# Dispatch kernel: up biases folded into the weights, and the units of two blocks split as 128+48 and 64+112

## The chip, the cores and the metric

One core of one Trainium2 chip. The metric is the device time of one execution in microseconds; the kernel before was run three times, with a median of 302.93 us.

## The reference

For x of 4 x 512 tokens of 128 features:

```
x = x + cross_attention(layernorm(x), ctx)            # 16 heads, 77 context rows per batch
n = layernorm(x)                                      # no scale, no shift
scores = softmax(n @ gate_w.T)                        # 8 experts
idx = top-2 of (scores + gate_b);  w = scores[idx]
expert(n) = silu((n @ w1 + b1) * (n @ w3 + b3)) @ w2 + b2     # 176 hidden units
out = x + sum over the 2 chosen of w * expert_e(n) + shared_expert(n)
```

All of it is float32. silu(p) is computed as 0.5 * p * (1 + tanh(p/2)).

## The kernel before

Each engine has its instruction list written out by hand, and semaphores tie them together; nothing is reordered by a planner. Four kinds of work follow each other, and partly overlap.

**Attention**, 16 tiles of 128 tokens (loop index i). TensorE forms the logits of a tile from 12 products of 32 rows each (`logits`, line 959), VectorE takes the maximum and subtracts it (lines 605 to 613), ScalarE takes the exponential, TensorE turns the probabilities and weighs the values (`weigh`, line 991), VectorE normalises (lines 620 and 622). After four tiles a batch is projected, added to x, and normalised again (`ln2`, `shift2`, `normalise2`), and the normalised tile is copied into rows `xpa` and `xpb`.

**Routing** of a batch is threaded into later tiles: `router` on TensorE, the scores, the softmax and `choose` on VectorE with `break_ties` on GpSimd between them, ranks on TensorE, places on VectorE, and `send` on GpSimd, which scatters the 512 x 2 rows into buckets in HBM (`xs`) with eight indirect DMAs. In VectorE's list `lower_biases` stands in tiles 8, 10 and 12 ahead of `normalise(i - 2)`; it waits for ScalarE's `upper_biases` (line 487).

**Blocks.** `SEQ` lists 28 steps, each of two blocks of 128 tokens: 8 steps of the shared expert, then 20 routed pairs, whose rows SyncE loads back from the buckets into a ring of 7 (line 277) after reading their row numbers from a table (line 273). In one step TensorE turns two blocks (`turn_block`, line 1068), forms both up products, 352 columns wide (`up`: a bias product with float32r operands, line 1091, then the weights, line 1092), turns the hidden units (`turn_h`, four transpositions, line 1103) and forms the output (`down`: lines 1116 and 1117, 128 and 49 rows, for each of the two blocks). Its list for step j is `turn_block(j+1)`, `up(j)`, `turn_h(j-1)`, `down(j-2)`. `turn_block(j)` waits for `p_ready` of step j-2, since both write the same PSUM banks, and `up(j)` begins with a load of the two expert numbers into registers (line 1080). Between `up` and `turn_h` lie ScalarE's copy of u (line 505), VectorE's product p (line 773), ScalarE's tanh (line 517) and VectorE's `gate` (line 787). The turned hidden units are moved by ScalarE (line 511) and VectorE (line 779), half each. `move_y` (line 802) scales the result, and GpSimd scatters it (line 369).

**End.** SyncE reads the scattered results back, VectorE adds them, and the output is stored.

The weights, the staged biases and the buckets' filler are loaded by SyncE after the placing of the values (lines 250 to 257), the up weights at line 255.

Of the kernel before, what the change touches and what calls it, by code (L numbers as in the profile page):

```python
# [8 lines left out]
E, HID = 8, 176  # L9
P = 128  # L10
# [17 lines left out]
HB = HID - P  # L28
CH = 3 * UV
ROW = P + 4  # L30
# [23 lines left out]
C_EB = C_ON + P  # L54
# [13 lines left out]
def build(nc, x, ctx_t, w_q, w_kv, w_out, gate_wt, w_up, b_up, w2a, w2b, b2, vecs, consts, fill, out, xs, zs):  # L68
# [7 lines left out]
    with st:  # L76
# [14 lines left out]
        bias_rows = sb("bias_rows", P, f32r)  # L91
        stg = [sb(f"stg{i}", CH) for i in range(2)]
        w_up_sb = sb("w_up_sb", (E + 1) * UV)
        b_st = sb("b_st", (E + 1) * UV, f32r)
        w2a_sb, w2b_sb = sb("w2a_sb", (E + 1) * D), sb("w2b_sb", (E + 1) * D)
# [32 lines left out]
        h_sb = [sb(f"h_sb{i}", 2 * 2 * P) for i in range(2)]  # L128
# [8 lines left out]
        ht = [pt[1][:, i * S:(i + 1) * S] for i in range(2)]  # L137
# [27 lines left out]

        def two(ap):
            return ap.rearrange("p (k n) -> p k n", k=2)
# [6 lines left out]
        stg_in = [sem(f"stg_in{i}") for i in range(2)]  # L174
        pads, w_his, b_los, w2_half = sem("pads"), sem("w_his"), sem("b_los"), sem("w2_half")
# [33 lines left out]
        ht_ps_ready, hta_ready, htb_ready = sem("ht_ps_ready"), sem("hta_ready"), sem("htb_ready")  # L209
# [5 lines left out]
        N_STG = 3  # L215
        QUERY_SLOTS = [2, 5, 9]
        BIAS_SLOTS = [8, 10, 12]
# [4 lines left out]
        def _(sp):  # L222
# [16 lines left out]
            def stage(k):  # L239
                if k == 2:  # L240
                    sp.wait_ge(b_los, 1)
                sp.dma_start(stg[k % 2][0:33, :], b_up[:, k * CH:(k + 1) * CH]).then_inc(stg_in[k % 2], 16)

# [25 lines left out]
            for s in range(NSB):  # L269
                k = s % RING  # L270
                if s >= RING:
                    sp.wait_ge(z_done[k], 32 * (s // RING))
                _, rows = nc.values_load_multi_w_load_instructions(
                    tab[0:1, NBLK + 2 * s:NBLK + 2 * s + 2], [SP_ENGINE], min_val=0, max_val=XROWS - P,
                    skip_runtime_bounds_check_because="a block's row follows from counts that sum to 4096")
                for i in range(2):
                    sp.dma_start(xblk[k][:, i * ROW:(i + 1) * ROW], xs[bass.ds(rows[i], P), :]).then_inc(blk_in[k], 16)

# [10 lines left out]
        def _(pool):  # L289
# [37 lines left out]

            def second_copy(b):
                pool.wait_ge(xn2_ready, NT * (b + 1))
                tiles = slice(b * NT, (b + 1) * NT)  # L330
                pool.tensor_copy(xpb3[:, tiles, 0:P], xpa3[:, tiles, 0:P]).then_inc(xpb_ready, 1)
# [20 lines left out]
            def send(b, tiles):  # L352
                if tiles[0] == 0:
                    pool.wait_ge(pads, 9)
# [42 lines left out]
            for a, c in ((xpa3, C_ZA), (xpb3, C_ZB)):  # L397
                pool.memset(a[:, :, P + 2:ROW], 0.0).then_inc(pads, 1)
                pool.tensor_copy(a[:, :, P:P + 1].bitcast(i32), cst[:, c:c + NI].bitcast(i32).unsqueeze(2)).then_inc(pads, 1)
            pool.wait_ge(pads, 5)  # L400
            for i in range(2):
                pool.memset(two(h_sb[i][:, :])[:, :, HID:HID + 1], 1.0).then_inc(pads, 1)
# [5 lines left out]
            keys(3)  # L408
            break_ties(0)
# [22 lines left out]
        def _(act):  # L432
# [37 lines left out]
            def normalise2(b):  # L470
                act.wait_ge(ln2_shift, b + 1)
                for t in range(NT):
                    i = b * NT + t
                    act.activation(xpa[:, i * ROW:i * ROW + P], tile_of(acc, i), ACT.Identity,
# [9 lines left out]

            def upper_biases(k):
                act.wait_ge(stg_in[k % 2], 16 * (k // 2 + 1))
                act.activation(b_st[0:33, k * CH:(k + 1) * CH], stg[k % 2][0:33, :], ACT.Copy).then_inc(w_his, 1)

            def small_weights():
                act.wait_ge(w2_in, 48)  # L490
                act.activation(w2a_sb[:, :], w2a_sb[:, :], ACT.Copy, scale=0.5).then_inc(w2_half, 1)
                act.activation(w2b_sb[0:HB, :], w2b_sb[0:HB, :], ACT.Copy, scale=0.5).then_inc(w2_half, 1)
                act.activation(bias_rows[:, :], cst[:, C_ON:C_ON + P], ACT.Copy).then_inc(w2_half, 1)
# [13 lines left out]
            def move_ht_a(j):  # L507
# [3 lines left out]
                act.activation(ht[j % 2][:, 0:2 * P], t_bank(0)[:, 0:2 * P], ACT.Copy).then_inc(hta_ready, 1)  # L511
# [14 lines left out]
            for i in range(NI + 2):  # L526
# [20 lines left out]
                if i == 6:  # L547
                    small_weights()
                if i in BIAS_SLOTS:
                    upper_biases(BIAS_SLOTS.index(i))  # L550
            move_block(0)
            for j in range(NSTEP + 1):
# [10 lines left out]
                if j >= 1:  # L563
                    move_ht_a(j - 1)
# [6 lines left out]
        def _(dve):  # L571
# [193 lines left out]
            def lower_biases(k):  # L765
                cols = slice(k * CH, (k + 1) * CH)
                dve.wait_ge(w_his, k + 1)
                dve.tensor_tensor(b_st[32:33, cols], stg[k % 2][32:33, :], b_st[32:33, cols].bitcast(f32),
                                  ALU.subtract).then_inc(b_los, 1)

# [3 lines left out]

            def move_ht_b(j):
# [472 lines left out]
```

## Time and profile before

| | us |
|---|---|
| runs | 299.59, 302.93, 304.08 |
| the profiled execution | 299.48 |
| its span | 297.7 |
| TensorE busy | 238.2 (80%) |
| VectorE busy | 159.1 (53%) |
| ScalarE busy | 111.6 (38%) |
| GpSimd busy | 112.0 (38%) |
| mean granted TensorE clock | 0.892 of full speed |

The span is what the profile sees; the profiled execution's time is 1.8 us longer. A row of a timeline begins with its start and its length in microseconds; "x2" merges two neighbouring instructions (a float32 product is two on TensorE), and the bracket gives the engine's idle time before the row and what ended it.

### The profile page before, as it was taken

To read this page: it belongs to the slowest core of one execution; us is meant where nothing else is said; L and a number is where in the kernel's file an instruction comes from. 1 tells how busy PE (TensorE), PEld (TensorE's weight loads), DVE (VectorE), ACT (ScalarE), POOL (GpSimd) and SP (SyncE) were. 2 spreads that over 40 slices of the span, in tenths; PEclk is the share of its full clock that TensorE was granted. 3 is DMA by queue.
4 is the path that set the end of the run, shared out by engine and by line. 5 is a ranking of instruction groups with operands and counts; after the bars stand their busy time and mean duration, and the time that the engine had idled before them with its cause. 6 is when DMAs were issued, how large, how long until landed. Compare 5 with 4: busy or idle time off the path is not lost.

```text
span 297.7 us, 4383 instructions
## 1 busy us (share of the span) xinstructions
PE 238.2 (80%) x1391; PEld 170.7 (57%) x1391; DVE 159.1 (53%) x385; ACT 111.6 (38%) x221; POOL 112.0 (38%) x134
## 2 busy tenths in 40 slices
PE   2639989789677969898989329999999999999600
PEld 1427878678566958565655215665665656656400
DVE  4498897959796891464168302424424334334116
ACT  0418565964464444335021102433434424333000
POOL 2797340221037426711452700023353443534610
PEclk9999999999899797997586757999999999999655
DMA  7101017500001000100010332001221212201157
GB/s 201 60 4 15 6 8 222 221 18 3 0 0 49 27 3 27 45 2 0 24 49 10 104 78 77 9 11 54 63 63 47 71 49 62 72 19 37 35 177 264
DMA packets 18446, 17.02 MB, mean 57 GB/s; under 512 B 7764, under 2 KB 15572, under 8 KB 18280
## 3 DMA queue, kind: packets, MB, share of 16 engines
q1 hardware_dynamic: 15733, 11.94, 14.2%
q0 software_dynamic: 2304, 4.79, 4.9%
q8 instruction: 12, 0.20, 0.3%
q14 instruction: 10, 0.08, 0.1%
q10 hardware_dynamic: 387, 0.01, 0.1%
HBM read 10.74 MB, written 6.91 MB: 59 GB/s over the span
## 4 chain that ended last, share of the span: by engine, by line
PE 52%; DVE 21%; issue 8%; DMA 6%; ACT 6%; POOL 4%; SPq 1%; POOLq 0%; DVEq 0%
PE ps_lg L1092 14%; PE ps_m L1117 7%; PE ps_lg L1091 6%; DVE mx L609 6%; DVE lg L613 6%; PE ps_m L1116 5%; PE ps_m L991 5%; PE ps_t L1103 4%; PE ps_lg L1068 3%; DMA vw<-zs 2%; DVE lg L605 2%; PE ps_t L972 2%; ACT lg L456 2%; POOL zs L369 1%; POOL xs L360 1%
## 5 line engine op out<-in xcount | busy, mean ns | idle before, releaser
L369 POOL DMA_INDIRECT zs<-vw,x_all x40 | 38.4, 960 | 73.5 <-DVE vw L802 67.4
L773 DVE TENSOR_TENSOR lg<-ps_lg,lg 128x352 f32<-128x352 f32 x28 | 14.7, 524 | 78.6 <-ACT lg L505 78.6
L1092 PE MATMUL ps_lg<-w_up_sb,xbt 128*128 (+1 forms) x112 | 52.9, 556 | 0.0
L991 PE MATMUL ps_m<-vw,pt 128*128 128x99 f32 (+1 forms) x320 | 42.5, 293 | 4.9 <-DVE x_all L622 4.8
L991 PEld LDWEIGHTS ps_m<-vw,pt 128*128 128x128 f32 x320 | 41.3, 208 | 7.3 <-issue 5.2
L505 ACT ACTIVATE lg<-ps_lg 128x352 f32<-128x352 f32 x28 | 13.0, 464 | 59.8 <-PE ps_lg L1092 59.8
L456 ACT ACTIVATE lg<-lg 128x1232 f32<-128x1232 f32 x16 | 19.7, 1231 | 35.3 <-DVE lg L613 35.3
L972 PE MATMUL ps_t<-cst,lg 128*128 128x128 f32 x160 | 25.1, 292 | 8.1 <-ACT lg L456 4.4
L1117 PE MATMUL ps_m<-w2b_sb,pt 49*128 (+1 forms) x112 | 28.8, 339 | 0.0
L464 ACT ACTIVATE pt<-ps_t 128x512 f32<-128x512 f32 (+1 forms) x48 | 23.2, 516 | 9.6 <-PE ps_t L972 9.6
L1116 PE MATMUL ps_m<-w2a_sb,pt 128*128 (+1 forms) x112 | 26.3, 318 | 0.7 <-DVE vw L802 0.7
L972 PEld LDWEIGHTS ps_t<-cst,lg 128*128 128x128 f32 x160 | 18.9, 151 | 12.1 <-ACT lg L456 6.7
L1091 PE MATMUL ps_lg<-b_st,bias_rows 33*128 (+1 forms) x56 | 25.3, 453 | 0.3 <-ACT xbt L499 0.3
L1092 PEld LDWEIGHTS ps_lg<-w_up_sb,xbt 128*128 128x128 f32 x112 | 18.1, 203 | 10.5 <-issue 10.5
L499 ACT ACTIVATE xbt<-ps_lg 128x256 f32<-128x256 f32 x28 | 10.6, 383 | 35.5 <-PE ps_lg L1068 35.5
L360 POOL DMA_INDIRECT xs<-xpa,idx_a x16 | 15.8, 990 | 18.6 <-DVE xpa L733 14.4
L1091 PEld LDWEIGHTS ps_lg<-b_st,bias_rows 33*128 33x128 f32 x56 | 10.9, 196 | 20.6 <-issue 20.6
L291 POOL TENSOR_TENSOR rstd<-veps,mhalf 128x4 f32<-128x4 f32 x8 | 8.2, 1030 | 36.1 <-DVE veps L639 23.1
L1117 PEld LDWEIGHTS ps_m<-w2b_sb,pt 49*128 49x128 f32 x112 | 17.5, 196 | 7.3 <-issue 1.1
L1116 PEld LDWEIGHTS ps_m<-w2a_sb,pt 128*128 128x128 f32 x112 | 18.1, 203 | 4.6 <-issue 1.3
L1103 PEld LDWEIGHTS ps_t<-cst,h_sb 128*128 128x128 f32 x112 | 15.4, 154 | 8.4 <-issue 5.7
L1103 PE MATMUL ps_t<-cst,h_sb 128*128 128x128 f32 x112 | 18.6, 294 | 0.3 <-DVE h_sb L787 0.3
(154 smaller groups left out, 353.5 us busy)
## 6 DMA issues: line engine op xcount, KB each, us to landing
x_all<-xs SPq DMA_DIRECT2D x40, 66.0 KB, 1.9
vw<-zs SPq DMA_DIRECT2D x4, 512.0 KB, 5.8
w_up_sb<-w_up SPq DMA_DIRECT2D x1, 1584.0 KB, 10.3
out<-acc SPq DMA_DIRECT2D x4, 256.0 KB, 2.4
x_all<-x SPq DMA_DIRECT2D x1, 768.0 KB, 6.1
zs<-vw,x_all POOLq DMA_INDIRECT x40, 2.3
w2a_sb<-w2a SPq DMA_DIRECT2D x1, 576.0 KB
xs<-fill SPq DMA_DIRECT2D x1, 528.0 KB, 5.9
```

Of the source, the lines that this page charges most:

```text
L360: pool.indirect_dma_start(xs, bass.IndirectOffsetOnAxis(ap=idx_a[:, i:i + 1].bitcast(u32), axis=0), xpa[:, i * ROW:(i + 1) * ROW], None).t ...
L369: pool.indirect_dma_start(zs, bass.IndirectOffsetOnAxis(ap=xblk[k][:, i * ROW + P:i * ROW + P + 1].bitcast(u32), axis=0), yo[k][:, i * D:( ...
L456: act.activation(lg[i % 2][:, 0:HZ], lg[i % 2][:, 0:HZ], ACT.Exp).then_inc(exp_done, 1)
L464: act.activation(pt[i % 2][:, g * BANK:g * BANK + cols], t_bank(k)[:, 0:cols], ACT.Copy).then_inc(pt_moved, 1)
L609: dve.tensor_reduce(m, src, AX, ALU.max).then_inc(mx_ready, 1)
L972: last = pe.transpose(tile_of(t_bank(k), c - 4 * g), tile_of(lg[i % 2], c), ident)
L991: last = pe.matmul(ps_m[:, o + w0:o + w1], tile_of(pt[i % 2], c), vw[:, v0 + w0:v0 + w1], start=(c == 0), stop=(c == NZC - 1))
L1091: pe.matmul(dst, bias_rows[0:33, :], b_st[0:33, cols], start=True, stop=False)
L1092: last = pe.matmul(dst, tile_of(xbt[j % 2], i), w_up_sb[:, cols], start=False, stop=True)
L1103: last = pe.transpose(tile_of(t_bank(n // 2), n % 2), tile_of(h_sb[j % 2], n), ident)
L1116: pe.matmul(dst, tile_of(ht[j % 2], 2 * i), w2a_sb[:, cols], start=True, stop=False)
L1117: last = pe.matmul(dst, tile_of(ht[j % 2], 2 * i + 1)[0:HB + 1, :], w2b_sb[0:HB + 1, cols], start=False, stop=True)
```

## The change

The up bias becomes the last row of the up weights. A normalised token's features sum to zero, so its last feature is the negative sum of the others: the old last row of the weights is subtracted from every other row (on the chip, by GpSimd, in `fold_weights`; the same for the router's weights), the last feature of the stored token is set to one, and the bias stands in the weights' last row. The bias products, the staging of the biases and their splitting go.

The hidden units of two blocks are laid side by side in three tiles of 128 in place of four of 256 columns in two: 128 of the first block; 48 of the first with a bias row and 64 of the second; 112 of the second with a bias row. So `turn_h` makes three transpositions, ScalarE alone moves the result, and `down` makes two tall products and two of 64 rows, one in the lower and one in the upper half of the rows, each block into its own PSUM bank. For a routed pair the 64 rows of weights of the upper half are fetched from HBM by SyncE with the block (`w2_up`). The factor 0.5 moves from the weights into `move_y`.

```diff
 # SyncE, after the placing of the values
+            sp.dma_start(gw_last_sb[:, :], gate_last).then_inc(gw_in, 16)
+            sp.dma_start(w_up_sb[:, :], w_up).then_inc(w_up_in, 16)
+            sp.dma_start(up_last_sb[:, :], up_last).then_inc(w_up_in, 16)
             sp.dma_start(w2a_sb[:, :], w2a).then_inc(w2_in, 16)
-            sp.dma_start(w2b_sb[0:HB, :], w2b).then_inc(w2_in, 16)
-            sp.dma_start(w2b_sb[HB:HB + 1, :], b2).then_inc(w2_in, 16)
+            sp.dma_start(w2m_sb[:, :], w2m).then_inc(w2_in, 16)
+            sp.dma_start(w2c_sb[0:HC + 1, :], w2c).then_inc(w2_in, 16)
             sp.dma_start(xs[DEAD:DEAD + E * P, :], fill[E * P:2 * E * P, :]).then_inc(dead_in, 16)
-            sp.dma_start(w_up_sb[:, :], w_up).then_inc(w_up_in, 16)
-            for k in range(N_STG):
-                stage(k)
...
+                _, (second,) = nc.values_load_multi_w_load_instructions(
+                    tab[0:1, 2 * s + 1:2 * s + 2], [SP_ENGINE], min_val=0, max_val=E,
                 for i in range(2):
                     sp.dma_start(xblk[k][:, i * ROW:(i + 1) * ROW], xs[bass.ds(rows[i], P), :]).then_inc(blk_in[k], 16)
+                sp.dma_start(w2_up[k][HS:P, :], w2m[HS:P, bass.ds(second * D, D)]).then_inc(blk_in[k], 16)
 # GpSimd: fold_weights() is called after keys(3), ahead of break_ties(0)
+            def fold_weights():
+                pool.wait_ge(gw_in, 32)
+                pool.tensor_tensor(gw_sb[:, :], gw_sb[:, :], gw_last_sb[:, :], ALU.subtract).then_inc(gw_folded, 1)
+                pool.wait_ge(w_up_in, 32)
+                for k in range(N_FOLD):
+                    cols = slice(k * CH, (k + 1) * CH)
+                    pool.tensor_tensor(w_up_sb[:, cols], w_up_sb[:, cols], up_last_sb[:, cols], ALU.subtract).then_inc(up_folded, 1)
 # ScalarE: upper_biases and small_weights go
+            def move_ht(j):
+                act.wait_ge(ht_ps_ready, j + 1)
+                if j >= 2:
+                    act.wait_ge(y_ready, j - 1)
+                act.activation(ht[j % 2], ps_m[:, 0:3 * P], ACT.Copy).then_inc(ht_ready, 1)
 # VectorE: lower_biases and move_ht_b go; move_y
-                    dve.tensor_tensor(dst, src, dst, ALU.add).then_inc(y_moved, 1)
+                    dve.scalar_tensor_tensor(two(dst), y_banks(), 0.5, two(dst), ALU.mult, ALU.add).then_inc(y_moved, 1)
-                    dve.tensor_tensor(two(yo[k]), two(src), w, ALU.mult).then_inc(y_moved, 1)
+                    dve.scalar_tensor_tensor(two(yo[k]), y_banks(), 0.5, w, ALU.mult, ALU.mult).then_inc(y_moved, 1)
 # TensorE: router, turn_block, up, turn_h, down
-                    pe.wait_ge(gw_in, 16)
+                    pe.wait_ge(gw_folded, 1)
-                    pe.wait_ge(blk_in[k], 32 * (s // RING + 1))
+                    pe.wait_ge(blk_in[k], 48 * (s // RING + 1))
-                    pe.matmul(dst, bias_rows[0:33, :], b_st[0:33, cols], start=True, stop=False)
-                    last = pe.matmul(dst, tile_of(xbt[j % 2], i), w_up_sb[:, cols], start=False, stop=True)
+                    last = pe.matmul(dst, tile_of(xbt[j % 2], i), w_up_sb[:, cols], start=True, stop=True)
...
+                for n in range(3):
+                    last = pe.transpose(tile_of(ps_m, n), tile_of(h_sb[j % 2], n), ident)
...
+                pe.matmul(y0, h0, w2a_sb[:, c0], start=True, stop=False)
+                pe.matmul(y1, h1[0:HC + 1, :], w2c_sb[0:HC + 1, c1], start=True, stop=False)
+                pe.matmul(y0, hm[0:HS, :], w2m_sb[0:HS, c0], start=False, stop=True)
+                wm = w2m_sb[HS:P, c1] if kind == "shared" else w2_up[s % RING][HS:P, :]
+                pe.matmul(y1, hm[HS:P, :], wm, start=False, stop=True).then_inc(y_ready, 1)
```

Here D, P = 128, HS = 64, HC = 112 and CH = 1056 (a third of the up weights' columns).

## Rows read from the trace of the kernel before

**Rows 1.** By stretch: PE, PEld, DVE, ACT, POOL busy us, PEclk, DMA, GB/s.

```profile
60.00:80.00 20.00, 16.00 (x151) 13.97 (x151) 14.69 (x27) 11.44 (x18) 3.30 (x4) 0.99 0.03 8
...
220.00:240.00 20.00, 20.00 (x88) 12.09 (x86) 7.59 (x18) 7.19 (x17) 8.41 (x9) 1.00 0.20 55
```

**Rows 2.** Timeline of one routed step: start us, length us, engine, line, work.

```profile
215.91 0.42 PE L1091 MATMUL ps_lg<-b_st,bias_rows 33*128 x1
...
216.26 0.86 PE L1092 MATMUL ps_lg<-w_up_sb,xbt 128*128 x2
...
217.05 0.42 PE L1091 MATMUL ps_lg<-b_st,bias_rows 33*128 x1
...
217.41 0.86 PE L1092 MATMUL ps_lg<-w_up_sb,xbt 128*128 x2
...
218.10 0.60 PE L1103 MATMUL ps_t<-cst,h_sb 128*128 128x128 f32 x4
...
218.30 0.46 ACT L505 ACTIVATE lg<-ps_lg 128x352 f32<-128x352 f32 x1 [1.90 <-PE ps_lg L1092]
...
218.54 0.39 PE L1116 MATMUL ps_m<-w2a_sb,pt 128*128 x2
...
218.80 0.52 DVE L773 TENSOR_TENSOR lg<-ps_lg,lg 128x352 f32<-128x352 f32 x1 [2.61 <-ACT lg L505]
...
220.10 0.44 PE L1068 MATMUL ps_lg<-cst,x_all 128*128 128x128 f32 x2
...
220.47 0.42 PE L1091 MATMUL ps_lg<-b_st,bias_rows 33*128 x1
```

**Rows 3.** TensorE's own table load, line 1080, whole run: min/median/max ns.

```profile
L1080 PEldq TENSOR_LOAD <-tab x20: 533/537/723, 182.5 to 267.3; - x20
```

**Rows 4.** Timeline of TensorE in the attention stage.

```profile
62.80 0.42 PE L959 MATMUL ps_lg<-kb_hi,q_hi 32*128 32x308 f32 x4
...
63.19 0.31 PE L959 MATMUL ps_lg<-kb_hi,q_lo 32*128 32x308 f32 x4
63.43 1.09 PE L972 MATMUL ps_t<-cst,lg 128*128 128x128 f32 x8
...
79.53 4.11 PE L991 MATMUL ps_m<-vw,pt 128*128 128x144 f32 x20 [1.96 <-DVE x_all L622]
...
91.53 0.31 PE L959 MATMUL ps_lg<-kb_hi,q_lo 32*128 32x308 f32 x4
```

**Rows 5.** Timeline of VectorE in the attention stage.

```profile
65.92 1.43 DVE L609 TENSOR_REDUCE mx<-ps_lg 128x16 f32<-128x1232 f32 x1
...
77.53 1.25 DVE L768 TENSOR_TENSOR b_st<-stg,b_st 1x1056 fp32r<-1x1056 f32 x1 [1.55 <-ACT b_st L487]
...
94.72 1.43 DVE L609 TENSOR_REDUCE mx<-ps_lg 128x16 f32<-128x1232 f32 x1
```

**Rows 6.** Timeline of GpSimd; in brackets the idle time before.

```profile
18.66 2.12 POOL L326 TENSOR_TENSOR x_all<-x_all,rstd 128x512 f32<-128x512 f32 x1
...
41.34 1.04 POOL L323 TENSOR_TENSOR x_all<-x_all,mv 128x512 f32<-128x512 f32 x1
...
72.24 0.64 POOL L337 TENSOR_TENSOR ceq<-ceq,cst 128x256 f32<-128x256 f32 x1 [10.55 <-DVE cgt L678]
...
161.62 0.96 POOL L360 DMA_INDIRECT xs<-xpa,idx_a  x1 [7.11 <-DVE xpa L733]
```

**Rows 7.** Timeline of TensorE among the shared blocks.

```profile
135.80 0.66 PE L912 MATMUL ps_x<-cst,xpa 128*128 128x128 f32 x4 [1.34 <-ACT xpa L474]
...
145.36 0.66 PE L1091 MATMUL ps_lg<-b_st,bias_rows 33*128 33x352 f32 x1
145.95 1.54 PE L1092 MATMUL ps_lg<-w_up_sb,xbt 128*128 128x352 f32 x2
```

**Rows 8.** SyncE's table load, one block, 206 to 210 us.

```profile
L273 SPq TENSOR_LOAD <-tab x1: 477/477/477, 206.3 to 206.3; - x1
```

**Rows 9.** SyncE's block loads, the same stretch.

```profile
L277 SPq DMA_DIRECT2D x_all<-xs x2: 333/333/333, 206.9 to 207.4; - x2
```

More of the change, by code:

```diff
@@ L28 @@
 HB = HID - P
+HS = 64
+HC = HID - HS
 CH = 3 * UV
+F1 = D - 1
 ROW = P + 4
@@ L53 @@
 C_ON = C_U + P
-C_EB = C_ON + P
+C_EB = C_ON
 C_J = C_EB + E
@@ L90, in build @@
         upper_b, ones_b = sb("upper_b", P, bf16), sb("ones_b", P, bf16)
[L91 to L95, printed above, removed]
+        w_up_sb, up_last_sb = sb("w_up_sb", (E + 1) * UV), sb("up_last_sb", (E + 1) * UV)
+        gw_last_sb = sb("gw_last_sb", E)
+        w2_up = [sb(f"w2_up{k}", D) for k in range(RING)]
+        w2a_sb, w2m_sb, w2c_sb = (sb(f"w2{n}_sb", (E + 1) * D) for n in "amc")
         k_f = sb("k_f", B * Z)
@@ L126, in build @@
         tab = sb("tab", 2 * NBLK + E, i32)
-        h_sb = [sb(f"h_sb{i}", 2 * 2 * P) for i in range(2)]
+        h_sb = [sb(f"h_sb{i}", 3 * P) for i in range(2)]
         xbt = [sb(f"xbt{i}", 2 * P) for i in range(2)]
@@ L136, in build @@
         t_sb = [lg[1][:, UV:2 * UV], lg[1][:, 2 * UV:3 * UV]]
-        ht = [pt[1][:, i * S:(i + 1) * S] for i in range(2)]
+        ht = [pt[1][:, i * 3 * P:(i + 1) * 3 * P] for i in range(2)]
         yo = [vw[:, k * 2 * D:(k + 1) * 2 * D] for k in range(RING)]
@@ L173, in build @@
         gw_in, w2_in, dead_in, fill_in = sem("gw_in"), sem("w2_in"), sem("dead_in"), sem("fill_in")
-        stg_in = [sem(f"stg_in{i}") for i in range(2)]
-        pads, w_his, b_los, w2_half = sem("pads"), sem("w_his"), sem("b_los"), sem("w2_half")
+        pads, up_folded, gw_folded = sem("pads"), sem("up_folded"), sem("gw_folded")
         rank_consts = sem("rank_consts")
@@ L275, in _ @@
                     skip_runtime_bounds_check_because="a block's row follows from counts that sum to 4096")
+                _, (second,) = nc.values_load_multi_w_load_instructions(
+                    tab[0:1, 2 * s + 1:2 * s + 2], [SP_ENGINE], min_val=0, max_val=E,
+                    skip_runtime_bounds_check_because="a count of at most 8 comparisons that hold")
                 for i in range(2):
                     sp.dma_start(xblk[k][:, i * ROW:(i + 1) * ROW], xs[bass.ds(rows[i], P), :]).then_inc(blk_in[k], 16)
+                sp.dma_start(w2_up[k][HS:P, :], w2m[HS:P, bass.ds(second * D, D)]).then_inc(blk_in[k], 16)
             for k in range(RING):
@@ L401, in _ @@
             for i in range(2):
-                pool.memset(two(h_sb[i][:, :])[:, :, HID:HID + 1], 1.0).then_inc(pads, 1)
+                pool.memset(two(h_sb[i][:, :])[:, :, HID:HID + 1], 2.0).then_inc(pads, 1)
             keys(2)
@@ L1097, in turn_h, with down @@
                 if j == 0:
+                    pe.wait_ge(ao_ready, NI)
+                else:
+                    pe.wait_ge(ht_ready, j)
+                for n in range(3):
+                    last = pe.transpose(tile_of(ps_m, n), tile_of(h_sb[j % 2], n), ident)
+                last.then_inc(ht_ps_ready, 1)
+            def down(j):
+                kind, s = SEQ[j]
+                pe.wait_ge(ht_ready, j + 1)
+                if j == 0:
                     pe.wait_ge(pt_moved, 3 * NI)
                 else:
[L1100 to L1118 removed]
+                    pe.wait_ge(y_moved, j)
+                h0, hm, h1 = (tile_of(ht[j % 2], n) for n in range(3))
+                c0, c1 = (bass.ds(e * D, D) for e in picked[j])
+                y0, y1 = (y_banks()[:, i, :] for i in range(2))
+                pe.matmul(y0, h0, w2a_sb[:, c0], start=True, stop=False)
[3 more added lines that the diff above has]
+                pe.matmul(y1, hm[HS:P, :], wm, start=False, stop=True).then_inc(y_ready, 1)
             pe.wait_ge(kv_in, 48)
```

91 lines of the change are left out of this document (21 added, 70 removed).

## The prediction

> **What bounds the kernel now.** I read the busy times by stretch first: they cut the run into stages with different limits. From 60 to 80 us no engine is full; from 220 to 240 us TensorE shows 20.00 of 20 us at full clock [rows 1]. So the routed steps look bound by TensorE, and attention by something else. Then the timelines. The reader should see three things.
>
> First, the routed step. From one first bias product to the next is 220.47 - 215.91 = 4.56 us [rows 2]. TensorE looks full, but its own line also closes a loop: up products, u on ScalarE, p on VectorE, then `turn_block` of the next but one block, which waits for p, then the load of the expert numbers, then the next up products. The bias row at 215.91, the second up product at 217.41, u at 218.30, p from 218.80 to 219.32, the next bias product at 220.47: 1.50 + 0.89 + 1.02 + 1.15 = 4.56 us [rows 2]. The last 1.15 holds the 0.537 us load, twenty of which stand in the run [rows 3]. So two limits lie on each other: TensorE's own work, and this loop.
>
> Second, attention. VectorE's chain sets the pace, and in tiles 8, 10 and 12 it stops for a one-row subtraction of 1.25 us, for which it first waits on ScalarE [rows 5].
>
> Third, between them, the last batch's routing chain runs through TensorE, VectorE and ScalarE to the start of the last sends at 161.62 us [rows 6], and TensorE works for much of that time at its lower clock: the granted clock from 160 to 180 us averages 0.59 [rows 1].
>
> **The change, part by part.**
>
> *Attention.* The staged biases go from SyncE, ScalarE and VectorE. What is late next is the logits of the following tile, or nothing. Tile 8: the maximum of tile 9 starts at 65.92 [rows 5]; its logits are done at 63.19 + 0.31 = 63.50 [rows 4]. Gain 2.42 us. Tile 10: 1.55 of waiting and 1.25 of work go [rows 5]: 2.80. Tile 12: the maximum at 94.72 [rows 5] could follow its logits, done at 91.53 + 0.31 = 91.84 [rows 4]: 2.88. Together **8.1 us**. ScalarE's halving of the weights and its casts go too, and count nothing further, since VectorE set the pace.
>
> *The folds* are added to GpSimd's list after the last keys, inside the 10.55 us in which it waited until 72.24 [rows 6], so from 61.7. Each covers 1056 columns; the nearest rows are 512-column operations of 1.04 and of 2.12 us [rows 6], so 2.15 to 4.37 us each, 6.4 to 13.1 for three. I take the low end, because VectorE then reads mostly PSUM, as it did beside the 1.04 us row. GpSimd is free at about 68.4; queued behind the folds is `break_ties`, wanted at 72.24 - 2.42 = 69.8. **Nothing** on the path; at the high end it comes 5.3 us late, of which VectorE's two passes over the next tile (1.43 us for the one shown, as much again) less the tie-break's two operations (0.64 shown, as much again) cover 1.5. `router(0)` now waits for the small fold (32 products' width, far under the 0.64 us of a 256-column row [rows 6]); it lands as the router was due, so 0 to 0.6 us, taken as 0. The doubled up-weight transfer moves ahead of the other weights in SyncE's list, and is issued before the tiles whose logits GpSimd's last keys serve; if it lands late, the folds are late, at the price just given. The output weights and the filler pushed behind it are wanted only when attention is over. Two more memsets on GpSimd and a normalised tile of 127 columns count nothing: GpSimd's stand in an early idle time, and ScalarE's grow no longer.
>
> *Shared blocks, up to the sends.* A bias product occupies TensorE for 216.26 - 215.91 = 0.35 us at full clock [rows 2], and 145.95 - 145.36 = 0.59 at the lower one [rows 7]. On the routing chain stand `up(0)` and `up(1)` before the last projection (4 x 0.35 = 1.40), `up(3)`, half of it at the lower clock (0.35 + 0.59), and `up(4)` (2 x 0.59 = 1.18). `up(2)` gains nothing: after it TensorE waits for the normalised tile, 1.34 us before 135.80 [rows 7], and that wait grows instead. Of the transpositions two of four-a-step lie on the chain, of the paired products three; a transposition is a quarter of 218.54 - 218.10 = 0.44, doubled at the lower clock, so 0.2 each, 0.4; a paired product saves between 0 and 0.39 (below), 0.8 taken for three. Sum **4.7 us**, 3.9 to 5.5.
>
> *First routed block.* SyncE gets a second table load, 0.477 us [rows 8] plus its register work, and a third DMA, 0.5 us after the second as the second is after the first [rows 9]. The third moves fewer rows than a block, and I take it to land as the others do. The first `turn_block` waits for all three: **+1.1 us**. Later blocks come from a ring of seven, and SyncE's 1.1 us a block become 2.2, well under a step. The step after this stall is at the lower clock: two bias products less (1.18) and one transposition less, **-1.3 us**.
>
> *Routed steps.* Twenty loads from 182.5 to 267.3 us [rows 3] give nineteen intervals. The loop loses its two bias products, 0.35 before the first up product and 217.41 - 217.05 = 0.36 before the second: 4.56 - 0.71 = 3.85 us. TensorE's own work loses these, one transposition (0.11) and, if the two 64-row products run side by side, one of four products in 220.10 - 218.54 = 1.56, so 0.39: 3.35 us; without that 3.74. Either is below 3.85, so the loop becomes the sole bound, and the fourth transposition and the pairing are worth nothing here. 19 x 0.71 = **13.5 us**. ScalarE's move grows from 256 to 384 columns, some 0.1 us by its 352-column row of 0.46 [rows 2], and VectorE's goes; neither is in the loop. `move_y` with three operands and two banks is taken at the old price: p, which reads two banks too, has 0.52 for 352 columns.
>
> What bounds the loop's new value: the 1.15 us may shrink by the register work for the bias operand (0.1), and TensorE may add holes where it changes between full height and 64 rows. The nearest rows are the 32-row logits: twelve products from 62.80 to 63.50, each group of four overlapping, and the next full-height work starts at 63.43 [rows 4], before they end. That bounds a change of height near 0; from above I put one product, 0.39. Taken: 0.
>
> The Trainium skill, TensorEngine Tiling (Array Packing), Key Properties, says that a change of tiling mode drains the engine. The rows on 32-row products show no such hole; by the page it would come twice a step, and it gives no price.
>
> *Tail.* The last step loses its two bias products and one paired product: **1.1 us**, all of it ahead of the last scatter.
>
> *Sum.* 8.1 + 4.7 - 1.1 + 1.3 + 13.5 + 1.1 = 27.6 us. From the profiled execution's 299.48 that is 271.9. That execution lies 3.45 us below the median, at the fast end of the three runs; from 302.93 the sum gives 275.3. I predict **275**.
>
> **Rivals.**
>
> *Drained pairs (0.10).* A change of height costs 0.39 us, twice a step. TensorE's own work is then 3.35 + 0.78 = 4.13, above the loop: 19 x 0.43 = 8.2 us instead of 13.5, and the shared blocks lose 2 more: 283. Against it speak the logits' rows; for it that the height changes here between single products. By the skill's tiling page this is the rule; the trace bears it out at no place I found.
>
> *Late folds (0.09).* They run at the high price; the tie-break comes 5.3 us late, 3.8 beyond its cover, and `choose(0)` holds VectorE's list, with all later tiles behind it: 279.
>
> *The loop gives way (0.06).* If the 1.15 us is mostly TensorE being occupied rather than its sequencer, the step goes to TensorE's own 3.35: 19 x 1.21 = 23 us, and 266.
>
> *Block fetches hold the step (0.03).* The extra load and DMA keep the routed step at 4.56: only the rest is gained, 289. Against: SyncE has 2.2 us of work in a step.
>
> *The clock falls in the routed steps (0.04).* This is the one on the slower side. The step now has idle time: 3.85 - 3.35 = 0.5 us. At the lower clock an up product takes 1.54 for 0.86 [rows 2, 7], 1.8 times, so TensorE's 3.35 to 3.74 become 6.0 to 6.7 us a step: 19 x 1.4 to 2.1 = 27 to 41 us more, less 14 us gained elsewhere: 316 to 330. It decides where holes are long enough: the clock was down after an idle time of 1.96 us (a weighing of 4.11 us) [rows 4] and after 1.34 us [rows 7], while 60 to 80 us, with 4 us of idle time in 20, kept 0.99 [rows 1]. Holes of half a microsecond lie on the safe side.
>
> **How the numbers follow.** My own case has 0.68. Its unknowns: the step between 3.75 and 3.95 (2 us either way), the shared part 0.8, attention 1.5, and the 4.5 us by which single runs differ. That is 268 to 282; with the faster rival's near end and the drained pairs the range is **266 to 284**, leaving out the fetches, the clock and some of the tails. Two per cent, 6 us, is about what a measurement of this kernel can tell from no change. All cases but the clock end below 296.9: faster 0.93, same 0.03 (all the dear bounds together), slower 0.04.
>
> **What would show it.** In the trace after: no one-row subtraction on VectorE, and the maxima of tiles 9, 11 and 13 right behind their logits; the three folds done before the tie-break is wanted; the last sends some 13 us earlier; the routed step at 3.85 us, with TensorE idle a few tenths in each while p and the table load are pending; the pair of 64-row products starting together. A step at 4.1 with no idle time would mean the drain, one of 3.4 that the loop was not the bound, a tie-break waiting on the folds that their price was wrong, and a granted clock below 0.9 from 180 us on the clock.

## The result, and the profile after

The kernel after takes **256.88 us** (median of four runs, 255.49 to 258.47) against 303.5 for the kernel before in the same comparison: a ratio of **0.850, 95% interval 0.840 to 0.861**. The forecast of faster holds; the time does not. 275 was forecast, and the result lies 9 us below the low end of the range. The profiled execution took 256.52 us with a span of 254.7, so 43.0 us less span than before, where the prediction's sum was 27.6. Some executions of a kernel take 1.5 to 4 per cent longer than its fastest: medians and ranges here hold them, ratios leave them out.

| from the two traces, us | predicted | measured | |
|---|---|---|---|
| attention: first up (or bias) product 121.89 → 113.77 | -8.1 | -8.1 | right in sum, in part by luck |
| folds on GpSimd | 0 | 0 | right |
| shared blocks: from there to the last sends, 39.7 → 29.3 | -4.7 | -10.4 | too small |
| last sends to the first routed `turn_block`, 15.0 → 16.2 | +1.1 | +1.2 | right |
| the step after the stall, 7.3 → 5.1 | -1.3 | -2.2 | too small |
| nineteen routed steps, 86.2 → 65.0 | -13.5 | -21.2 | too small |
| tail, 27.6 → 25.3 | -1.1 | -2.3 | too small |
| sum | -27.6 | -43.0 | |

Busy time by stretch of the kernel after (PE, PEld, DVE, ACT, POOL, granted clock, DMA share, GB/s), to set against [rows 1]:

```profile
200.00:220.00 20.00, 17.30 (x101) 11.81 (x99) 7.63 (x17) 10.17 (x24) 11.47 (x12) 1.00 0.29 81
```

TensorE no longer fills the routed steps: 17.30 of 20 us, at full clock. One such step in the timeline of the kernel after, to set against [rows 2]:

```profile
181.25 1.45 PE L1071 MATMUL ps_lg<-w_up_sb,xbt 128*128 x4 [0.35 <-issue]
...
182.53 0.49 PE L1081 MATMUL ps_m<-cst,h_sb 128*128 128x128 f32 x3
...
182.73 0.46 ACT L507 ACTIVATE lg<-ps_lg 128x352 f32<-128x352 f32 x1 [1.41 <-PE ps_lg L1071]
...
182.86 0.39 PE L1094 MATMUL ps_t<-w2a_sb,pt 128*128 x2
...
183.08 0.39 PE L1095 MATMUL ps_t<-w2c_sb,pt 113*128 x2
...
183.22 0.53 DVE L765 TENSOR_TENSOR lg<-ps_lg,lg 128x352 f32<-128x352 f32 x1 [1.41 <-ACT lg L507]
...
183.40 0.37 PE L1096 MATMUL ps_t<-w2m_sb,pt 64*128 x1
...
183.40 0.37 PE L1098 MATMUL ps_t<-w_up,pt 64*128 64x128 f32 x1
...
183.82 0.44 PE L1049 MATMUL ps_lg<-cst,x_all 128*128 128x128 f32 x2
...
184.61 0.56 PE L1071 MATMUL ps_lg<-w_up_sb,xbt 128*128 x1 [0.35 <-issue]
```

The loop that the prediction followed now sets the step alone: up products 181.25 to u 182.73 (1.48), from there to the end of p at 183.75 (1.02), and on to the next up products at 184.61 (0.86), together 3.36 us. TensorE idles 0.35 us in each, behind the load of the expert numbers, which has not changed (compare [rows 3]):

```profile
L1060 PEldq TENSOR_LOAD <-tab x20: 532/538/722, 163.4 to 227.9; - x20
```

Two things stand out against [rows 2]. The two up products took 2.19 us with their bias products (215.91 to 218.10); now they take 1.28 (181.25 to 182.53). So 0.91 went, where two bias products of 0.35 and 0.36 had been counted. And the output products need 0.96 us (182.86 to 183.82) instead of 1.56.

GpSimd in the kernel after, to set against [rows 6]; the bracket is its idle time before:

```profile
61.68 7.23 POOL L336 TENSOR_TENSOR w_up_sb<-w_up_sb,up_last_sb 128x1056 f32<-128x1056 f32 x3
70.16 0.64 POOL L347 TENSOR_TENSOR ceq<-ceq,cst 128x256 f32<-128x256 f32 x1 [1.24 <-DVE cgt L676]
...
143.08 0.96 POOL L370 DMA_INDIRECT xs<-xpa,idx_a  x1 [1.15 <-DVE xpa L731]
```

The folds start at 61.68 (61.7 had been read), last 2.4 us each, and GpSimd still waits 1.24 us for the tie-break. The last sends start 18.5 us earlier, at 143.08.

Not every step is 3.36 us: two are 4.37 and 4.11, and the last, behind which no block is left to turn, is 2.57. TensorE at the first of the two:

```profile
188.04 0.41 PE L1049 MATMUL ps_lg<-cst,x_all 128*128 128x128 f32 x2 [0.79 <-DMA w_up<-w2m]
```

and in the chain of waits (start, length, what) before that point:

```profile
179.99 2.61 DMA zs<-vw,x_all
184.61 3.29 DMA w_up<-w2m
```

The new fetch of 64 rows of weights, issued last of a block's three, is what `turn_block` waits for: a scatter must free the ring's slot, then the fetch takes 3.29 us here (2.1 in the median of the 20, 3.7 at most). With the step of 3.51 us behind the first, the two cost about 2 us in the run.

### The profile page after: what moved, and what is told of

Its sections match the earlier page's. It is cut to its first block, busy times and chain, and to the rows that moved or that the text cites. A ratio compares the mean times of both kernels' runs of the same rounds, so it can differ in the third digit from the quotient of the medians.

```text
span 254.7 us, 4176 instructions
## 1 busy us (share of the span) xinstructions
PE 181.5 (71%) x1307; PEld 143.3 (56%) x1307; DVE 145.2 (57%) x354; ACT 108.5 (43%) x215; POOL 118.9 (47%) x140
## 4 chain that ended last, share of the span: by engine, by line
PE 38%; DVE 18%; issue 13%; DMA 11%; POOL 10%; ACT 6%; SPq 3%; POOLq 1%; DVEq 0%; ACTq 0%
PE ps_lg L1071 10%; PE ps_m L972 6%; PE ps_t L953 5%; DVE lg L611 4%; DVE mx L607 4%; DMA w_up<-w2m 3%; POOL xs L370 3%; DMA zs<-vw,x_all 3%; POOL xs L372 3%; PE ps_t L1096 3%; PE ps_lg L1049 2%; DMA vw<-zs 2%; POOL zs L379 2%; PE ps_lg L940 2%; PE ps_m L1081 2%
## 5 line engine op out<-in xcount | busy, mean ns | idle before, releaser
L1071 PE MATMUL ps_lg<-w_up_sb,xbt 128*128 (+1 forms) x112 | 42.2, 502 | 7.6 <-issue 5.3
L972 PE MATMUL ps_m<-vw,pt 128*128 128x99 f32 (+1 forms) x320 | 39.0, 278 | 0.7 <-ACT pt L476 0.7
L773 DVE SCALAR_TENSOR_TENSOR h_sb<-lg 128x352 f32<-128x352 f32 x28 | 14.7, 526 | 15.4 <-ACT lg L519 15.4
L1049 PE MATMUL ps_lg<-cst,x_all 128*128 128x128 f32 x40 | 8.9, 306 | 15.1 <-DMA w_up<-w2m 15.1
L607 DVE TENSOR_REDUCE mx<-ps_lg 128x16 f32<-128x1232 f32 x12 | 17.2, 1435 | 3.6 <-PE ps_lg L940 3.6
L372 POOL DMA_INDIRECT xs<-xpb,idx_b x16 | 16.3, 1019 | 4.9 <-issue 4.9
L611 DVE TENSOR_TENSOR lg<-ps_lg,mx 128x1232 f32<-128x1232 f32 x12 | 17.3, 1442 | 0.4
L519 ACT ACTIVATE lg<-lg 128x352 f32<-128x352 f32 x28 | 13.9, 497 | 7.8 <-DVE lg L765 7.8
L513 ACT ACTIVATE pt<-ps_m 128x384 f32<-128x384 f32 x28 | 13.6, 486 | 5.4 <-PE ps_m L1081 5.4
L1081 PEld LDWEIGHTS ps_m<-cst,h_sb 128*128 128x128 f32 x84 | 11.1, 145 | 8.3 <-issue 4.6
```

Of the source, the lines that this page charges most:

```text
L372: pool.indirect_dma_start(xs, bass.IndirectOffsetOnAxis(ap=idx_b[:, i:i + 1].bitcast(u32), axis=0), xpb[:, i * ROW:(i + 1) * ROW], None).t ...
L607: dve.tensor_reduce(m, src, AX, ALU.max).then_inc(mx_ready, 1)
L611: dve.tensor_tensor(dst, src, m.unsqueeze(3).broadcast_to([P, NG, GH, Z]), ALU.subtract).then_inc(lg_sub, 1)
L972: last = pe.matmul(ps_m[:, o + w0:o + w1], tile_of(pt[i % 2], c), vw[:, v0 + w0:v0 + w1], start=(c == 0), stop=(c == NZC - 1))
L1071: last = pe.matmul(dst, tile_of(xbt[j % 2], i), w_up_sb[:, cols], start=True, stop=True)
L1081: last = pe.transpose(tile_of(ps_m, n), tile_of(h_sb[j % 2], n), ident)
```

## The experiments

**The question.** Most of the surplus lies in two rows of the table (13.4 of 15.4 us), and in both TensorE multiplies. One theory, *heights*: a product of few rows next to one of 128 costs TensorE time beyond its own, on either side, and the kernel **before** had eight such neighbours in a step (two 33-row bias products, two 49-row output products), of which the change removes six. This is the prediction's rival of drained pairs turned round. A rival, *loop*: the bias products cost their 0.35, and the 1.15 us between p and the next up products was mostly TensorE being busy. Others: the second PSUM bank for the outputs, the change between float32r and float32 operands at each bias product, and the number of rows itself. The order of the output products in the kernel before speaks for heights; these rows stand between those of [rows 2]:

```profile
218.85 0.48 PE L1117 MATMUL ps_m<-w2b_sb,pt 49*128 x2
219.27 0.49 PE L1116 MATMUL ps_m<-w2a_sb,pt 128*128 x2
219.69 0.49 PE L1117 MATMUL ps_m<-w2b_sb,pt 49*128 x2
```

A 128-row product follows its 49-row neighbour after 0.42 us, and a 49-row one follows it after 0.42, though a 128-row product next to its like is 0.22.

**More rows, less time.** Three kernels are the kernel before with short products widened to 128 rows, the new rows being zeros: the output product, the bias product, and both.

```diff
 # b_down128: GpSimd zeroes w2b_sb before its load; TensorE, down
-                    last = pe.matmul(dst, tile_of(ht[j % 2], 2 * i + 1)[0:HB + 1, :], w2b_sb[0:HB + 1, cols], start=False, stop=True)
+                    last = pe.matmul(dst, tile_of(ht[j % 2], 2 * i + 1), w2b_sb[:, cols], start=False, stop=True)
 # b_bias128: the staged biases have 128 rows, 126 of them zero; TensorE, up
-                    pe.matmul(dst, bias_rows[0:33, :], b_st[0:33, cols], start=True, stop=False)
+                    pe.matmul(dst, bias_rows[:, :], b_st[:, cols], start=True, stop=False)
 # b_both128: both
```

b_down128. 

> The kernel before, with the second product of each block widened from 49 rows to 128 (rows of zeros), so that all four output products of a step are full height; order, banks and accumulation stay. Height theory (a product of 64 rows or fewer next to a full-height one makes TensorE wait, each time the height changes): the four products go from 1.56 us a step to about 0.9 (0.22 each, as two full-height ones take in the changed kernel), and the step from 4.56 to about 4.3, since the loop through p then binds; the total falls by 5 to 9 us, to about 295. Bank theory (two products in a row that accumulate in the same place wait for each other; the changed kernel alternates banks): nothing changes, 1.56 and 4.56 us, 302. Rows theory (cost goes by rows): slower, above 1.6 us.

b_bias128. 

> The kernel before, with the bias product widened from 33 rows to 128 (rows of zeros, staged with the rest); it stays a float32r product ahead of each float32 one. Height theory: the four up products of a step go from 2.19 us to about 1.7 (0.2 and 0.64 each), the step from 4.56 to about 4.05, the total falls by 9 to 13 us, to about 291. Type theory (the change between float32r and float32 makes the wait) and bank theory: 2.19 and 4.56 us, 302 or a little more for the longer staging transfers.

b_both128. 

> Both widenings: no change of height is left in a step. Height theory: TensorE's own work in a step falls to about 3.4 us, the loop through p binds at about 3.7 to 3.8, the total falls by 15 to 20 us, to about 285, though TensorE now multiplies more rows than before. Bank and type theories: 302.

| kernel | median us | ratio to before, 95% | routed step |
|---|---|---|---|
| before | 303.23 | | 4.56 |
| b_down128 | 290.69 | 0.963 (0.952 to 0.973) | 4.27 to 4.39 |
| b_bias128 | 277.68 | 0.910 (0.894 to 0.927) | 3.78 |
| b_both128 | 272.06 | 0.900 (0.892 to 0.908) | 3.68 |

The totals fell by more than expected: 12.5 us for 5 to 9, 25.6 for 9 to 13, 31.2 for 15 to 20. Of the steps only that of b_bias128 came out clearly shorter than expected (3.78 for 4.05); much of the rest lies among the shared blocks, which the expectations had left out (39.7 us before, 36.0, 34.2 and 32.2 in these three). The four output products of b_down128, and the up products of b_both128:

```profile
216.94 0.39 PE L1119 MATMUL ps_m<-w2a_sb,pt 128*128 x2
217.17 0.39 PE L1120 MATMUL ps_m<-w2b_sb,pt 128*128 x2
217.39 0.39 PE L1119 MATMUL ps_m<-w2a_sb,pt 128*128 x2
217.62 0.39 PE L1120 MATMUL ps_m<-w2b_sb,pt 128*128 x2
217.84 0.38 PE L1071 MATMUL ps_lg<-cst,x_all 128*128 128x128 f32 x2
```

```profile
219.33 0.42 PE L1094 MATMUL ps_lg<-b_st,bias_rows 128*128 x1 [0.36 <-issue]
219.59 0.75 PE L1095 MATMUL ps_lg<-w_up_sb,xbt 128*128 x2
219.91 0.59 PE L1094 MATMUL ps_lg<-b_st,bias_rows 128*128 x1
220.34 0.75 PE L1095 MATMUL ps_lg<-w_up_sb,xbt 128*128 x2
220.93 0.60 PE L1106 MATMUL ps_t<-cst,h_sb 128*128 128x128 f32 x4
```

The same products, with more rows and in the same bank: 0.90 us for four outputs in place of 1.56, and 1.60 for the up part in place of 2.19. The bank and the number of rows fall as causes, and so does the change between float32r and float32, which b_bias128 and b_both128 keep. Where the time lies, the weight loads show (engine PEld), first of the kernel before, in the step of [rows 2], then of b_both128:

```profile
217.40 0.30 PEld L1092 LDWEIGHTS ps_lg<-w_up_sb,xbt 128*128 128x128 f32 x2 [0.17 <-issue]
...
218.43 0.30 PEld L1116 LDWEIGHTS ps_m<-w2a_sb,pt 128*128 128x128 f32 x2
218.85 0.29 PEld L1117 LDWEIGHTS ps_m<-w2b_sb,pt 49*128 49x128 f32 x2
219.27 0.30 PEld L1116 LDWEIGHTS ps_m<-w2a_sb,pt 128*128 128x128 f32 x2
```

```profile
219.43 0.35 PEld L1095 LDWEIGHTS ps_lg<-w_up_sb,xbt 128*128 128x128 f32 x2
...
221.48 0.30 PEld L1120 LDWEIGHTS ps_m<-w2b_sb,pt 128*128 128x128 f32 x2
```

Between products of one height a load runs ahead of its product, beside the one before: 219.43 for the up product at 219.59, 221.48 for 221.59. Where the height changes it starts with its product: 217.40 for 217.41 [rows 2], 218.85 for 218.85, 219.27 for 219.27. The first output product after the transpositions, of their height, has its load ahead in both kernels (218.43 for 218.54). Nothing was taken out of the kernel, and two thirds of the change's gain is there (0.900 against 0.850).

**Without the bias.** Next, the kernel before with no bias products and no staging (the up biases are left out of the result), once with its 49-row output products and once with these widened.

```diff
-                    pe.matmul(dst, bias_rows[0:33, :], b_st[0:33, cols], start=True, stop=False)
-                    last = pe.matmul(dst, tile_of(xbt[j % 2], i), w_up_sb[:, cols], start=False, stop=True)
+                    last = pe.matmul(dst, tile_of(xbt[j % 2], i), w_up_sb[:, cols], start=True, stop=True)
 # stage, upper_biases, lower_biases go; b_nobias128 also has b_down128's edit
```

b_nobias. 

> As the one above, but with the second output product left at 49 rows: the changes of height that remain are four a step, all among the output products (1.56 us for four). The change priced as in the prediction (a bias product costs its 0.35, nothing else goes) would give a step of 3.85 us here and some 271 us in all. By the theory that up products next to 33-row products are slowed beyond that: up products 1.28 to 1.3 us, the loop at 3.4 to 3.7 us (p's end to the next up product still lengthened by the output products of 1.56), 260 to 266 us.

b_nobias128. 

> The kernel before without bias at all: no bias products, no staging of the biases on SyncE, ScalarE and VectorE (it leaves the up biases out of the result), and with the second output product widened from 49 to 128 rows. It keeps the old split 128 + 48, four transpositions a step and VectorE's second move. If the change's gain is the bias work plus the changes of height, and the new split with its 64-row pair is worth nothing, this runs as the kernel after does: step 3.36 to 3.45 us, total 255 to 259 us against 256.9. If the new split is worth something by itself (one transposition, one move, the pair), the step stays at 3.6 and the total at 261 us or more.

b_nobias: 263.14 us (261.55 to 266.63), ratio 0.879 (0.854 to 0.904). b_nobias128: **255.56** (254.53 to 258.82), 0.856 (0.842 to 0.870), which is the kernel after's time within the noise. A step of b_nobias and one of b_nobias128:

```profile
200.81 1.35 PE L1078 MATMUL ps_lg<-w_up_sb,xbt 128*128 x4
202.00 0.60 PE L1089 MATMUL ps_t<-cst,h_sb 128*128 128x128 f32 x4
202.43 0.39 PE L1102 MATMUL ps_m<-w2a_sb,pt 128*128 x2
202.75 0.48 PE L1103 MATMUL ps_m<-w2b_sb,pt 49*128 x2
203.16 0.49 PE L1102 MATMUL ps_m<-w2a_sb,pt 128*128 x2
203.58 0.48 PE L1103 MATMUL ps_m<-w2b_sb,pt 49*128 x2
204.00 0.44 PE L1056 MATMUL ps_lg<-cst,x_all 128*128 128x128 f32 x2
204.27 1.35 PE L1078 MATMUL ps_lg<-w_up_sb,xbt 128*128 x4
```

```profile
198.90 1.45 PE L1081 MATMUL ps_lg<-w_up_sb,xbt 128*128 x4 [0.37 <-issue]
...
200.62 0.39 PE L1105 MATMUL ps_m<-w2a_sb,pt 128*128 x2
...
201.51 0.39 PE L1059 MATMUL ps_lg<-cst,x_all 128*128 128x128 f32 x2
202.26 1.45 PE L1081 MATMUL ps_lg<-w_up_sb,xbt 128*128 x4 [0.36 <-issue]
```

With the 49-row products TensorE has no idle time and sets a step of 3.46, not the 3.85 that a price of 0.35 for each bias product would have given; without them the loop sets 3.36, exactly as in the kernel after. So the new split into 128+48 and 64+112, with one transposition and one move less and the 64-row pair, gained nothing measurable that b_nobias128 does not have. Its total was given as 255 to 259 for this outcome, 261 or more for the other.

**Attention.** The kernel before without VectorE's one-row subtraction (the lower half of the split biases is left out of the result), alone and with both products widened.

```diff
-                dve.tensor_tensor(b_st[32:33, cols], stg[k % 2][32:33, :], b_st[32:33, cols].bitcast(f32),
-                                  ALU.subtract).then_inc(b_los, 1)
...
-                    pe.wait_ge(b_los, N_STG)
+                    pe.wait_ge(w_his, N_STG)
```

b_nolower. 

> The kernel before without VectorE's one-row subtraction in tiles 8, 10 and 12; the lower half of the bias split is left out, everything else stays. If the attention term of the prediction is right, the first up product starts 8.1 us earlier (at 113.8 in place of 121.9) and the total falls by about 8, to 294; if other work fills the holes, by less than 4.

b_both128_nolower. 

> The kernel before with both short products widened to 128 rows, and without VectorE's one-row subtraction (it leaves the lower half of the split biases out of the result). If the gains add: 272.1 - 6.5 = 265.5 us, 263 to 268. What then still separates it from the one without bias products is two full-height bias products a step, 3.68 against 3.36 to 3.45 us. If the shared part's clock takes back what attention gains, 269 to 272.

b_nolower: 296.22 us (294.78 to 299.09), ratio 0.981 (0.966 to 0.995); its first up part starts at 114.38 instead of 121.89, 7.5 of the 8.1 us, but its last sends only 3.4 us earlier (158.20). What attention gained, the clock among the shared blocks partly took back in that profiled run: the granted clock was 0.50 of full speed (1.2 GHz) from 129 to 160 us there, and from 138 to 151 us in the kernel before. 294 had been expected. b_both128_nolower: 265.54 (262.04 to 268.11), 0.891 (0.858 to 0.923), the 265.5 that adding the two gains gives.

**The 64-row pair.** The kernel after with its two 64-row products made full height: the middle tile against all of its rows, and zeros in the weights of the other block.

```diff
-                pe.matmul(y0, hm[0:HS, :], w2m_sb[0:HS, c0], start=False, stop=True)
-                wm = w2m_sb[HS:P, c1] if kind == "shared" else w2_up[s % RING][HS:P, :]
-                pe.matmul(y1, hm[HS:P, :], wm, start=False, stop=True).then_inc(y_ready, 1)
+                pe.matmul(y0, hm, w2m_sb[:, c0], start=False, stop=True)
+                wm = w2_sh[:, :] if kind == "shared" else w2_up[s % RING][:, :]
+                pe.matmul(y1, hm, wm, start=False, stop=True).then_inc(y_ready, 1)
```

a_untiled. 

> The changed kernel with its two 64-row products made full height (zeros in the other half of the weights), so that no change of height is left in a step and the pair no longer runs side by side. Height theory: the four output products take 4 x 0.22 = 0.88 us in place of 0.96, the step stays at 3.36 because the loop through p binds, the total stays within 1 per cent of 256.9. Rival (running the pair side by side is what made the output products short): they take 1.3 us or more, the step grows by what the loop doesn't cover, the total is 258 to 265.

255.29 us (253.70 to 259.01), ratio 0.849 (0.838 to 0.861); step 3.36, as in the kernel after:

```profile
195.59 0.39 PE L1101 MATMUL ps_t<-w2a_sb,pt 128*128 x2
...
196.26 0.39 PE L1105 MATMUL ps_t<-w_up,pt 128*128 128x128 f32 x2
196.54 0.44 PE L1056 MATMUL ps_lg<-cst,x_all 128*128 128x128 f32 x2
```

0.95 us for four full products against 0.96 with the pair. That the pair saves one product is true, since both start at 183.40; but it starts 0.32 us after the product before it, and the next product 0.42 after it, and that returns it. The 0.42 in this step could be a wait for p, which ends at 183.75, just ahead of 183.82; the last pair of the run of the kernel after has no `turn_block` behind it, and shows the same 0.42 without that wait:

```profile
228.98 0.37 PE L1096 MATMUL ps_t<-w2m_sb,pt 64*128 x1
...
229.40 1.45 PE L1071 MATMUL ps_lg<-w_up_sb,xbt 128*128 x4
```

(For a_untiled 0.88 had been expected; its last interval, 0.28, does hold a wait for p.)

**The loop.** The kernel after with the load of the expert numbers moved ahead of `turn_block`'s wait for p (a_early), with SyncE's table loads and weight fetch moved ahead of its waits for the ring and the sends (a_ahead), and with both.

```diff
 # a_early: the load leaves up(j) and becomes pick(j); TensorE's list for step j begins
+                if j < NSTEP:
+                    pick(j)
 # a_ahead: SyncE, per block: table loads, then
+                if s >= RING:
+                    sp.wait_ge(y_ready, step_of("pair", s - RING) + 1)
+                sp.dma_start(w2_up[k][HS:P, :], w2m[HS:P, bass.ds(second * D, D)]).then_inc(blk_in[k], 16)
 # and only then the waits for z_done (for s == 0: the filler and the sends) and the two block loads
```

a_early. 

> The changed kernel with TensorE's load of the expert numbers moved ahead of the wait for p, out of the loop. Loop theory: the 0.54 us load leaves the loop, and an undisturbed step falls from 3.36 to about 2.85, where TensorE's own work binds; but the ring of seven then holds the steps (each block waits for its predecessor's scatter and three transfers), so that the mean step stays at 3.3 to 3.4 and the total falls by 0 to 3 us. TensorE theory (its own work binds at 3.36 already): no step gets shorter.

a_ahead. 

> The changed kernel with SyncE's table loads and the fetch of the 64 rows of weights moved ahead of the waits for the scatters (and, for the first block, ahead of the wait for the sends). Ring theory: the two steps of the profile that wait for the weights' transfer (about 1 us each, with a smaller one behind) disappear, the mean step falls from 3.42 to 3.36, the first routed block starts 1 to 2 us earlier after the last sends; the total falls by 3 to 4 us, to 253. If the transfers are hidden anyway: 257.

a_early_ahead. 

> Both moves. Loop and ring theory together: the step falls to about 2.85 us, TensorE's own work; 19 x 0.5 = 10 us and the 3 to 4 of the ring: 242 to 245. If either theory is wrong, 250 or more.

a_untiled_early_ahead. 

> The kernel after with the early table load and the early SyncE work (247.6 us), and its two 64-row products made full height. There TensorE's own work sets the step (2.76 us), so a price or a gain of the 64-row pair must show: if pairing is worth its one product less (0.22), the step grows to 2.9 or 3.0 and the total to 250 to 252 us; if pairing and its two changes of height cancel, 2.75 to 2.80 us and 246 to 250; if the changes of height cost more than pairing gives, below 2.7 and under 246.

a_early: 251.05 us (248.42 to 254.58); the undisturbed step falls to 2.76, but stalls on the ring raise some to 3.6 to 4.1. The gain of 6 us is double the most that was expected. a_ahead: 254.36 (252.16 to 255.47), ratio 0.850 (0.838 to 0.862): no stall is left in the routed steps, and the first routed block comes 1.75 us earlier, between two copies of u 16.80 apart instead of 18.55; in the total a gain is not shown, since the runs of the two kernels all but touch (255.47 and 255.49) and their ratios to the kernel before are the same 0.850. Both: **247.63** (243.64 to 250.02), for 242 to 245 expected, with two stalled steps left, of 4.06 and 3.93 us: there `turn_block` waits for the block's own load behind a scatter (3.50 and 3.20 us), so the fetch of weights was not all of it. Full height on top: 246.23 (243.19 to 246.72), ratio 0.822 (0.803 to 0.841). These last two beat both kernels. A step of a_early_ahead:

```profile
194.07 1.36 PE L1076 MATMUL ps_lg<-w_up_sb,xbt 128*128 x4
...
196.55 0.44 PE L1051 MATMUL ps_lg<-cst,x_all 128*128 128x128 f32 x2
196.83 0.47 PE L1076 MATMUL ps_lg<-w_up_sb,xbt 128*128 x1
```

TensorE has no idle time, which had been taken as its being the bound. It is not quite: p (195.96, 0.53 long) ends at 196.49, and `turn_block` follows at 196.55; in single steps of both versions its weight load waits 0.16 to 0.19 us for p. So loop and TensorE's work lie on each other here, and the last run cannot price the pair alone; like a_untiled, it shows no gain from the pair.

## Why the prediction was wrong

**Routed steps: the step that failed, in two places.** "The loop loses its two bias products, 0.35 before the first up product and 217.41 - 217.05 = 0.36 before the second: 4.56 - 0.71 = 3.85 us." First, the price. The 0.35 is the spacing from the bias product to its up product; it leaves out what the change of height puts on the product behind, since an up product spaced 0.79 and 0.69 us there is 0.60 to 0.64 among its like (two take 1.19 us in b_nobias and 1.28 in the kernel after). The pair of bias products held 0.91 us: 0.32 are the products at full height (1.60 - 1.28), 0.59 the changes of height (2.19 - 1.60). In TensorE's own list, which sets the step both in the kernel before and in b_nobias, they held 4.56 - 3.46 = 1.10. Second, the last 1.15 us of the loop was not the loop's. `turn_block` began at 220.10, 0.78 us after p had ended at 219.32, because the slow output products stood before it in TensorE's list: TensorE's queue alone set 4.56, and the loop had slack. Where nothing stands before it, p to the next up product is 0.86 (kernel after) and 0.29 goes.

The terms give every step that the loop sets: 4.56 - 0.29 = 4.27 (b_down128), less 0.59 = 3.68 (b_both128), less 0.32 = 3.36 (b_nobias128, the kernel after). The two others are TensorE's own sums: b_bias128 3.78, b_nobias 3.46. So the mechanism forecast for after, the loop as sole bound with TensorE idle a few tenths, was right, and its length wrong by 0.49 us a step; eighteen steps at 3.36 and a last one of 2.57 would take 63.05 us and 64.98 were measured, the rest being the ring's stalls.

**The bound on changes of height, "Taken: 0", and the rival of drained pairs.** The bound came from the 32-row logits, the wrong row: in a step of the kernel before, the output products alternate 128 and 49 rows at 0.42 us, and the trace had that. The rival was written with the sign reversed: it looked for the change of height in what was added, not in what was removed. The place where the trace bears the rule out, which it did not find, is the stretch from 218.54 to 220.10. The Trainium skill, TensorEngine Tiling (Array Packing), Key Properties, says that a change of tiling mode drains the engine; the runs fit that, though no kernel here asks for a tiling mode and no row shows one changing. What they give is a price, 0.1 to 0.2 us into a short output product and 0.2 out of it. The rival of the loop giving way named the right direction and nearly the right total for the steps (23 us; 21.2 came), but for another reason: the step did not go to TensorE's own work, it met the loop at 3.36.

**Shared blocks.** Predicted 4.7, measured 10.4, from the same two errors: up and output products stand on the routing chain too. From the first up part to the last sends the profiled runs show 39.7 us before, 32.2 with both products widened, 35.0 without bias but with 49-row outputs, 30.3 without either, 29.3 after. So 7.5 of the 10.4 went when the two products were widened. Part of that is the clock, which the runs do not separate: the granted clock was 0.50 (1.2 GHz) in 17.2 of the 39.7 us before, in 6.8 of the 32.2 with both widened and in 4.8 of the 29.3 after. b_nolower, whose products are those of the kernel before, had it in 29.6 us and needed 43.8; by these two a microsecond at the lower clock costs 0.33, so some 3.4 of the 7.5 would be the clock, an estimate. Before, TensorE went to the lower clock at 138 us, after an idle time of 1.34 us [rows 7]; in the kernel after it kept the full clock through the same work,

```profile
126.43 0.65 PE L893 MATMUL ps_x<-cst,xpa 128*128 128x128 f32 x4 [2.14 <-ACT xpa L486]
126.92 1.35 PE L1071 MATMUL ps_lg<-w_up_sb,xbt 128*128 128x352 f32 x4
```

after a longer idle time of 2.14 us. b_nobias128 and b_both128 show the lower clock after the same 2.14. What decides it no run here tells; it stays open.

The step after the stall was sized too small for the same first reason: its up part, at the lower clock, went from 3.98 us (177.24 to 181.22) to 2.34 (159.79 to 162.13), so 1.64 where two bias products at 0.59 had been counted. What made the tail's 2.3 us out of 1.1 was not taken apart.

**What held.** Attention came out at 8.1, but that the sum met to the tenth is luck. The maxima of tiles 9, 11 and 13 start at 63.57, 76.27 and 87.52 us, so the three tiles gained 2.35, 2.67 and 2.18 for 2.42, 2.80 and 2.88 forecast [rows 5], together 7.2. The other 0.9 came after the last maximum, where the lower clock fell on a weighing before (4.00 us, from 113.77) and mostly on transpositions after (the weighing at 106.96 took 2.69). b_nolower shows that taking out the subtraction does it: 7.5 us, with ScalarE's casts still there. The folds were hidden at 2.4 us each; the third DMA and second table load cost 1.2 us ahead of the first routed block, for 1.1 forecast. The fetch that was taken "to land as the others do" did not quite: two stalls, about 2 us. The split, counted at next to nothing in the routed steps, was worth nothing that these runs can tell (255.56 without it, 256.88 with it).

## What to carry to other kernels

Before pricing a removed instruction, read the spacing of its neighbours against the same instruction among its like: what goes is the difference for the whole group, not the instruction's own row. When an engine shows no idle time, check whether the wait that you take for the end of a loop had already been satisfied when the engine came to it. And a product of few rows between full ones is worth widening with zeros before anything cleverer is built: here that alone took 10% off the kernel.

## What the runs showed of the hardware

At the full granted clock a float32 product of 128 columns takes 0.22 us with 113 or 128 rows among its like; alternating with 49 rows, either kind takes 0.42 (the first of a row 0.32). At a change of height the weight load no longer ran 0.1 to 0.16 us ahead of its product but began with it. The Trainium skill, TensorE: Matmul & The Clock Gate, Part 3, says in its list of what overlaps that a weight load overlaps with running products only where the row groups differ; the traces here show otherwise, and the measurement decides: the load overlaps within one height, on the same rows (219.43 for 219.59, 221.48 for 221.59), and does not at the changes to and from 33 and 49 rows (217.40 for 217.41, 218.85 for 218.85). Two changes around a 64-row pair cost 0.10 and 0.20 us, somewhat more than the one product of 0.22 that running the pair side by side saves. Widening the 33-row float32r bias product of 352 columns to 128 rows took 0.59 us from a step with two of them. Where between 64 and 113 rows the change lies was not tried. A fetch of 64 rows of weights took 2.1 us in the median of 20 and 3.7 at most, beside the scatters.
